# Two banks by turns, an earlier dynamic kernel and a projection among the maxima, ahead of the first attention unit

### Which function is being tuned?

```python
x = x + _L0_conv_ref(_gn(x), ...)   # block 0: convolution whose 3x3 kernel depends on the image
x = x + _L1_conv_ref(_gn(x), ...)   # block 1: attention over 8x8 windows, 8 heads of 16
# _gn: normalise over groups of 4 channels and all points
# block 0
f = relu(Wc @ x + bc)                                    # 128 -> 32 channels
gk1 = relu(mean(x) @ Wc.T + bc); g_kern = gk1 * Wkk + bkk
sk = relu(Wc @ block_max(x) + bc)                        # maxima of 3x3 blocks of 16x16 points
dynW = relu(Wck @ [g_kern, sk] + bck)                    # the dynamic kernel, 32 x 32 x 3 x 3
out = Wf @ (conv3x3(f, dynW) + b_ad) + bf
# block 1: each window attends to its 3x3 neighbour windows (576 keys, those outside masked)
q, k, v = split(x @ w_qkv.T + b_qkv)
out = softmax(q * d**-0.5 @ k9.T, masked) @ v9 @ w_proj.T + b_proj
```

### Which lines change?

In `FIRST`, PN, A and DYN move ahead of the F pieces, and the six QK pieces of the second head group, with QM behind each, move from behind the maxima to places among them (after maximum steps 44, 47, ... 59 of 0 to 63). MT now comes last. Pieces of `FIRST` whose bank is read by ScalarE (or, for the first group's QK, by ScalarE and VectorE) use `misc` and `score[1]` by turns; where the piece before has the same reader, TensorE waits only for the piece before that one. VectorE no longer waits for the first weights and the GpSimd constants before its first statistics; TensorE still does.

```diff
--- before.py
+++ after.py
@@ -269,11 +269,18 @@
     ("close", 0): pieces_of(0, LIVE + ("NP", "P2", "COPY")),
     ("last", 1): pieces_of(1, ("NP", "N0", "N1", "P0", "P1")) + [(END, ("N", BANDS - 1, n)) for n in range(N_PARTS)] + [(END, ("P", BANDS - 1, n)) for n in range(2)],
 }
-FIRST = ([p for _, p in by_slot(stats_first())] + [("XN0", r) for r in range(K)] + [("PN", 0)] + [("F", k) for k in range(CHUNKS)]
-         + [("A", 0), ("A", 1), ("DYN", 0), ("Y", 0), ("Y", 1)] + [("O", n) for n in range(8)] + [("ST", 1, k) for k in range(CHUNKS)]
+
+FIRST = ([p for _, p in by_slot(stats_first())] + [("PN", 0)] + [("XN0", r) for r in range(K)] + [("A", 0), ("A", 1), ("DYN", 0)]
+         + [("F", k) for k in range(CHUNKS)] + [("Y", 0), ("Y", 1)] + [("O", n) for n in range(8)] + [("ST", 1, k) for k in range(CHUNKS)]
          + [("GM", 1), ("GV", 1)] + [("XN1", b) for b in range(BANDS)] + [("READY", 0)] + [("QK", 0, k) for k in range(CHUNKS)]
-         + [("V", 0, k) for k in range(V_STEPS)] + [("MT", 0)]
-         + [p for k in range(CHUNKS) for p in ((("QM", 1, k - 1),) if k else ()) + (("QK", 1, k),)] + [("QM", 1, CHUNKS - 1)])
+         + [("V", 0, k) for k in range(V_STEPS)])
+QK1_FIRST = {N_MAX - 20 + 3 * k: k for k in range(CHUNKS)}
+for _n in range(N_MAX):
+    FIRST.append(("MAX", _n))
+    if _n in QK1_FIRST:
+        _k = QK1_FIRST[_n]
+        FIRST += [("QM", 1, _k - 1), ("QK", 1, _k)] if _k else [("QK", 1, _k)]
+FIRST += [("QM", 1, CHUNKS - 1), ("MT", 0)]
 PIECES = {key: [p for _, p in pieces] for key, pieces in PHASES.items()}
 PIECES["first", 0] = FIRST
 
@@ -299,6 +306,17 @@
         _used += PER_LOOP * LOOPS
     else:
         _used += len(JOBS[_part])
+
+
+
+LEFT_BY = {"A": "act", "F": "act", "Y": "act", "O": "act", "V": "act", "QK0": "dve", "QK1": "act"}
+_engine = lambda p: LEFT_BY.get(p[0] + (str(p[1]) if p[0] == "QK" else ""), "one")
+_jobs = [p for p in FIRST if p[0] in ON_MISC]
+TURNS = {p for q, p in zip(_jobs, _jobs[1:]) if _engine(p) == _engine(q) != "one"}
+
+
+def second_bank(part, piece):
+    return part == "first" and _engine(piece) != "one" and JOBS[part][piece] % 2 == 1
 
 
 def misc(part, it, piece):
@@ -705,9 +723,10 @@
                     return
                 f = a + 1 + g if p[:2] in FRONT_EARLY else a + 1
                 n = misc(part, it, p)
-                t = mp
-                if part != "first" or n > 1:
-                    pe.wait_ge(s_taken, n - 1)
+                t = score[1] if second_bank(part, p) else mp
+                before = n - 2 if part == "first" and p in TURNS else n - 1
+                if before > 0:
+                    pe.wait_ge(s_taken, before)
                 kind = p[0]
                 if kind == "GM":
                     pe.wait_ge(s_mv, 2 * f + p[1] + 1)
@@ -891,9 +910,8 @@
             for p in PIECES["first", 0]:
                 if p[0] == "READY":
                     ready()
-                if p[0] == "MT":
-                    for n in range(N_MAX):
-                        max_step(0, n, 0)
+                if p[0] == "MAX":
+                    max_step(0, p[1], 0)
                 piece(p, "first", 0, -1, 1 if p[0] == "MT" else 0)
             phase("open", 0, 0, 0, 0)
             for i in range(LOOPS):
@@ -1187,8 +1205,6 @@
                 nc.vector.memset(t[:, :], 0.0).then_inc(s_acc, 1)
             nc.vector.memset(max_side[:, :, :, :], 3e38).then_inc(s_side, 1)
             dve.wait_ge(s_side, 1)
-            dve.wait_ge(s_w, LOADED)
-            dve.wait_ge(s_zero, 4)
 
             def ready():
 
@@ -1204,9 +1220,9 @@
             for p in PIECES["first", 0]:
                 if p[0] == "READY":
                     ready()
+                if p[0] == "MAX":
+                    max_step(0, p[1])
                 if p[0] == "MT":
-                    for n in range(N_MAX):
-                        max_step(0, n)
                     place_max(0)
                 piece(p, "first", 0, -1, 1 if p[0] == "MT" else 0)
             phase("open", 0, 0, 0, 0)
```

### What does the profiler show before the change?

The page is one execution under the profiler, slowest core; times in us unless marked ns, Lnnn a source line. Parts: engine busy times, 40 slices in busy tenths (PEclk is TensorE's granted clock), DMA queues, the critical chain, the costliest instruction groups (busy, mean ns, idle before and its releaser), DMA issues.

```text
span 4560.5 us, 252953 instructions
## 1 busy us (share of the span) xinstructions
PE 4139.1 (91%) x115608; PEld 2749.8 (60%) x115608; DVE 3709.4 (81%) x7431; ACT 3222.4 (71%) x6689; POOL 1159.6 (25%) x1484
## 2 busy tenths in 40 slices
PE   4899999999999989999999899999999999999998
PEld 1466666666666656666666666666666666666664
DVE  3788888888888878888888789888889888888874
ACT  1477677777777767677777677777777777776776
POOL 1222222222223222223222222222222222222220
PEclk9799999999999999999999999999999999999999
DMA  2244343343343343432443433443433443433431
GB/s 47 57 95 83 68 91 62 78 94 77 74 91 60 81 94 66 82 76 64 94 91 65 86 68 72 94 79 71 91 64 76 94 84 67 91 64 75 94 62 36
DMA packets 161308, 348.50 MB, mean 76 GB/s; under 512 B 44801, under 2 KB 94593, under 8 KB 156145
## 3 DMA queue, kind: packets, MB, share of 16 engines
q1 hardware_dynamic: 160240, 332.32, 36.3%
HBM read 38.85 MB, written 37.75 MB: 17 GB/s over the span
## 4 chain that ended last, share of the span: by engine, by line
PE 64%; DVE 18%; ACT 7%; issue 6%; DMA 3%; SPq 2%; POOL 0%; ACTq 0%; POOLq 0%; DVEq 0%
PE misc L699 17%; PE mxp L699 17%; PE score L699 16%; PE acc_a L699 9%; DVE block_pair L1129 6%; PE acc_b L699 5%; ACT probs L969 4%; DVE block_side L1129 4%; DMA q_rows<-side_hl 2%; DVE rest L1096 2%; ACT split L935 1%; DMA k_rows<-split 1%; DVE split L1099 1%; ACT v_tok L951 1%; DVE turned L1167 1%
## 5 line engine op out<-in xcount | busy, mean ns | idle before, releaser
L969 ACT ACTIVATE probs<-score 128x512 f32<-128x512 f32 (+2 forms) x5120 | 2568.7, 533 | 796.4 <-PE score L699 722.5
L1129 DVE TENSOR_REDUCE block_pair<-mxp 128x4 f32<-128x512 f32 x3072 | 1912.2, 677 | 315.3 <-PE mxp L699 307.3
L699 PE MATMUL score<-q_rows,k_rows 104*32 104x256 bf16 (+2 forms) x36864 | 1919.1, 271 | 170.9 <-ACT probs L969 82.3
L699 PE MATMUL mxp<-k_rows,q_rows 96*32 96x256 bf16 (+2 forms) x38912 | 1483.5, 260 | 101.1 <-issue 87.2
L699 PEld LDWEIGHTS score<-q_rows,k_rows 104*32 104x32 bf16 x36864 | 964.5, 96 | 938.4 <-ACT probs L969 467.2
L699 PEld LDWEIGHTS mxp<-k_rows,q_rows 96*32 96x32 bf16 x38912 | 939.9, 97 | 296.0 <-issue 127.1
L699 PE MATMUL acc_a<-probs,v_tok 128*17 128x256 f32 (+4 forms) x15360 | 978.7, 336 | 21.9 <-issue 18.0
L1129 DVE TENSOR_REDUCE block_side<-mxp 128x8 f32<-128x512 f32 x1024 | 650.2, 679 | 90.4 <-PE mxp L699 86.9
L699 PEld LDWEIGHTS acc_a<-probs,v_tok 128*17 128x17 f32 x15360 | 423.4, 98 | 187.1 <-issue 83.6
L642 POOL TENSOR_TENSOR split<-rest,split 128x384 bf16<-128x384 f32 x384 | 355.7, 929 | 704.6 <-DVE split L1099 442.2
L699 PE MATMUL acc_b<-probs,v_tok 128*17 128x256 f32 (+2 forms) x8704 | 506.9, 299 | 6.4 <-issue 6.3
(11 more groups left out here) (82 smaller groups left out, 2784.8 us busy)
## 6 DMA issues: line engine op xcount, KB each, us to landing
q_rows<-split SPq DMA_DIRECT2D x256, 216.0 KB, 4.2
k_rows<-split SPq DMA_DIRECT2D x256, 216.0 KB, 4.8
x_in<-in_x SPq DMA_DIRECT2D x32, 1152.0 KB, 7.3
q_rows<-split SPq DMA_DIRECT2D x256, 144.0 KB, 4.8
k_rows<-split SPq DMA_DIRECT2D x256, 144.0 KB, 4.1
out<-x_old SPq DMA_DIRECT2D x96, 384.0 KB, 2.7
v_tok<-v_tok SPq DMA_DIRECT2D x256, 102.0 KB, 3.9
q_rows<-split SPq DMA_DIRECT2D x256, 72.0 KB, 3.2
```

The source lines that it names most:

```text
L699: last = nc.tensor.matmul(o[part, :], lhsT[:, part], rhs, start=start, stop=stop, skip_group_check=True)
L969: nc.scalar.activation(probs[s % 2][:, j, 0:w], score[n % 2][:, 0:w], ACT.Exp).then_inc(s_ex, 1)
L1129: nc.vector.tensor_reduce(dst, src, AX.X, ALU.max).then_inc(s_mr, 1)
```

### How long did it take before?

| what | value |
|---|---|
| time, median of 3 executions | 4560.03 us (4547.85 to 4560.59) |
| the profiled execution's own time, and its span | 4562.34 us, 4560.5 us |
| busy share of TensorE, VectorE, ScalarE, GpSimd | 91%, 81%, 71%, 25% |
| mean granted TensorE clock | 0.981 of full |
| first unit: first scores on TensorE, first exponential on ScalarE | 155.58 us, 158.36 us |

### What happened to the run time?

The edit saved 0.8% of the run time.

| what | before | after |
|---|---|---|
| time, median | 4555.93 us (6 runs, 4546.0 to 4560.59) | 4518.6 us (6 runs, 4508.67 to 4528.32) |
| ratio, 95% interval | | 0.992 (0.9902 to 0.9939) |
| the profiled execution's own time, and its span | 4562.34 us, 4560.5 us | 4528.32 us, 4526.5 us |
| mean granted TensorE clock | 0.981 | 0.982 |

The account below looks back on a forecast made before the run. Before the first exponential a chain through all engines, with nothing overlapping, sets the time. Savings of 3.4 + 16 + 7 + 7 = 33 us give about 4527 us, 0.7% less, range 4513 to 4541.

Parts of the forecast that it names:

- what the stretch ahead of the first unit loses comes off the end: First 158 us, before the first exponential: nothing overlaps there, so savings shorten the whole; the loop behind stays the same.
- the forecast's way to end slower: Loop entered with another alignment or lower granted clock: each of 64 units costs 0.7 us more, 4572 us; slower 0.02.
- Early statistics: Start: first statistics no longer wait for a weight load; group mean moves from 15.1 to 11.8, saving 3.4 us.
- Block 0: F, Y and O pieces ahead of the first projection: turns of banks and the dynamic kernel under F save 16 us.
- The part for the dynamic kernel: In block 0: it runs under F, so most of 6.14 us before Y and the A pieces' 1.3 go; about 6.5.
- The part for the turns: In block 0: alternating banks save 5 x 0.75 and 7 x 0.75 us, with 0.6 for the second Y.
- First group's projection: Projection before the first maxima: 1.50 us work and 1.36 idle per piece; five times about 1.4 saved, 7 us.
- Value projection by turns brings nothing: Turns for V save nothing, because the maxima wait for the row loads, which start at the last split.
- Second group's projection: Moved among the maxima: of 18.8 us behind the transposed maxima about 7 stay; 5 given back; net 7 us.
- TensorE then needs about 2.6 us where VectorE needs 1.8: Among the maxima: three 0.60 us steps per 1.4 us projection; five or six such groups give back 5 us.

### Why was the prediction right, and what was mis-sized?

The forecast was 4527 us, with 4513 to 4541 as the range; the kernel took 4518.6 us, 37.3 less than before, where 33 had been forecast. A second, larger set of 22 executions of the kernel before has its median at 4551.4 us instead of 4555.9, from which the gain would be 32.8 us, so the medians don't tell 33 from 37; the moments in the profiled executions do.

The main cause, outright: ahead of the first attention unit nothing overlaps, and there the change takes away waits of TensorE on the one PSUM bank, and with them part of the time in which TensorE's matmuls run at half rate. With all pieces put back in one bank, and all else of the change kept, the first exponential came at 139.8 us instead of 120.2, and the kernel took 4538.2 us instead of 4518.6. So the two banks carry 19.6 of the 38.2 us by which the first exponential of the changed kernel is early. With one bank, the other 18.6 us split in the trace into 10.0 up to the first maxima, from the dynamic kernel's place ahead of the 1x1 convolution and the earlier statistics, and 8.6 behind them, from the second group's projection among the maxima. With two banks that last place is worth 10.0: with the projection put back behind the maxima the first exponential came at 130.1. The dynamic kernel's place and the statistics were not run apart; the one-bank trace puts 3.1 us on the statistics and 6.8 on the order.

Step by step:

- That what the stretch ahead of the first unit loses comes off the end: right. 38.2 us there, 37.3 in the medians, or 32.8 against the larger set. From there on the profiled executions took 4402 us before and 4406 after, which is 0.07 us for each of the 64 units, where the forecast's way to end slower asked for 0.7.
- Early statistics, 3.4 us: 2.8. The group mean went from 15.13 to 12.34 us; TensorE's own wait for the first weights ended at 12.3 us (12.0 in the one-bank execution), not at 11.8.
- Block 0, 16 us: 17.4 from the group mean to the first projection. The part for the dynamic kernel, forecast at 6.5, held: with all pieces in one bank this stretch was 6.8 us shorter than before. The part for the turns, forecast at 9.6, measured 10.5, but this nearness is luck, the difference of two sizes that the forecast did not have. TensorE's matmuls came to run at about twice the rate (F groups 1.50 to 0.82 us from the fifth on, Y 3.11 to 1.66), and a new wait of 7.3 us for the output weights took most of that back. With these weights loaded first, the stretch took 31.7 us instead of 39.8, the first projection came at 43.7 us instead of 52.1 and the first exponential at 111.6 instead of 120.2; 1.0 us of this was there before the weights were needed. The forecast had no look at when these loads land: in the changed kernel they are issued at about 29 us, behind the loads of block 1.
- First group's projection, 7 us: 7.8. The span from its start to the first maxima fell from 27.3 to 19.4 us. All of it is the two banks: with one it was 27.3 us again. TensorE's groups fell from 1.50 to 0.85 us only in the last two of the six pieces, and TensorE's waits that are left there, 0.25 us before the third and 0.38 before the fifth, are for VectorE.
- Value projection by turns brings nothing: right. TensorE now ends it earlier and waits 5.95 us for the row loads, where it had waited 0.71.
- Second group's projection, 12 us saved behind the maxima and 5 given back in them: the mis-sized term. Behind the transposed maxima 12.8 us were saved, as said, but only 2.4 to 2.7 were given back: the maxima take 42.65 us with the projection among them, 40.22 without. The step that failed was "TensorE then needs about 2.6 us where VectorE needs 1.8". It took the projection at 1.4 us. In the trace it takes 1.5 and 1.4 us in the first two pieces and 0.82 from the third on, so that three maxima and a projection then fit into 1.8 us: VectorE waited 0.64 and 0.37 us near the first two pieces and then no more. The turns have a part in it: with one bank the maxima took 44.5 us, so 4.3 to 4.5 were given back, near the 5 of the forecast. Half of the 2.4 us, 1.2, isn't TensorE at all, but two copies on VectorE (below).

So the sum, 33 us, came within 5 us of the 38.2 at the first exponential because what it left out pulled both ways: TensorE's higher rate and a cheaper insertion on one side, the wait for the output weights on the other.

That the rate is a cause of its own was measured on the kernel before: with spare matmuls put into TensorE's idle time behind the F, O and projection pieces, and every wait kept, O groups fell from 1.19 to 0.69 us and the first exponential came 7.5 us sooner (150.8 us; the kernel took 4540.6 us, ratio 0.9976, interval 0.9956 to 0.9996). Waiting less thus pays twice, once for the wait and once for the matmuls around it; how much of the 19.6 us of the two banks is the one and how much the other was not separated.

### What carries over to other kernels?

In a chain that nothing overlaps, a second bank can remove not only the wait but also some of the slow rate that TensorE has between waits (here F groups of 1.50 us became 0.82): price both, and take matmul durations from a stretch where the same operation runs as closely packed as it will after the change; the busy share alone doesn't tell it (below). When a stage is to end 10 us sooner, look up when each of its operands is loaded; the next wait is likely to be a load queued behind others that are not yet needed. Work that is hidden among steps paced by another engine costs what exceeds that engine's pace, and what the other engines' part of it takes from that engine (here 1.2 of 2.4 us), and the steps with free room are found by comparing the two durations at the rate that will hold there.

### What did the runs show of the hardware?

**The rate of TensorE, and the column for it.** The same projection group took 1.50 us and 0.82 us. This is a window and a line of the kernel before, and two windows of the kernel after (start and end, length, busy us of PE, PEld, DVE, ACT and POOL with counts, granted clock, DMA share, GB/s):

```profile
142.00:158.00 16.00, 8.71 (x60) 1.69 (x56) 3.24 (x7) 8.92 (x18) 10.02 (x11) 0.50 0.02 3
```

```profile
151.62 1.51 PE L699 MATMUL misc<-xn,qk_w 128*32 128x384 f32 x8 [1.17 <-ACT rest L940]
```

```profile
82.00:90.00 8.00, 8.00 (x136) 2.53 (x132) 8.00 (x14) 0.00 (x0) 0.00 (x0) 0.50 0.84 152
102.00:107.00 5.00, 4.51 (x101) 1.86 (x90) 4.93 (x9) 2.95 (x8) 3.66 (x4) 1.00 0.01 3
```

At a granted clock of 0.50, that is 1.2 GHz, the groups take 1.51 us; at 1.00, 2.4 GHz, 0.82. But the column also says 1.00 for the first 100 us of the kernel before, where the same groups take 1.50 us. In the kernel after, the F groups, of the same size, take 1.51 us at 20.94 and 0.82 at 23.28, with the column at 1.00 throughout. So early in these traces the durations tell the rate, and this column doesn't. The rate rose after TensorE had worked with no idle time since 18.38 us, and in the kernel before with spare matmuls after three O pieces in a row. While TensorE waited for the output weights from 29.5 to 36.8 us the column fell: it is 1.00 from 30 to 32 us and 0.50 from 34 to 36. The busy share doesn't tell the rate either: from 82 to 90 us, where VectorE paces the maxima, TensorE is shown busy all the time and the column says 0.50. What the durations show of the first 100 us agrees with the Trainium skill, page "TensorE: Matmul & The Clock Gate", section "What's actually happening", which has the array at half rate by default and lets activity release it.

**VectorE copies beside GpSimd.** The kernel after, at the end of the maxima:

```profile
112.11 0.91 POOL L660 TENSOR_TENSOR split<-rest,split 128x384 bf16<-128x384 f32 x1 [0.62 <-ACT split L977]
...
112.34 0.72 DVE L1162 COPY max_side<-max_sets 128x24 f32<-128x24 f32 x1
...
112.98 0.16 DVE L1163 COPY max_side<-max_sets 64x24 f32<-64x24 f32 x1
113.07 0.91 POOL L647 TENSOR_TENSOR rest<-rest,split 128x384 f32<-128x384 f32 x1
113.15 0.86 DVE L1164 COPY max_side<-max_sets 64x24 f32<-64x24 f32 x1
```

Two copies of 24 elements took 0.72 and 0.86 us. With the projection behind the maxima, and GpSimd idle, they took 0.17 each:

```profile
110.73 0.17 DVE L1160 COPY max_side<-max_sets 128x24 f32<-128x24 f32 x1
110.81 0.16 DVE L1161 COPY max_side<-max_sets 64x24 f32<-64x24 f32 x1
110.99 0.17 DVE L1162 COPY max_side<-max_sets 64x24 f32<-64x24 f32 x1
```

Each slow one ends within 0.04 us of the GpSimd operation that was under way when it began. That is 1.2 us on the path, which moving GpSimd's work into the maxima brought with it. It depends on where the copies fall: with one bank, and the projection still among the maxima, they began as a GpSimd operation ended and took 0.17, 0.16 and 0.18 us. The reductions, which read PSUM, kept their 0.60 us beside the same operations. The Trainium skill, page "SBUF — State Buffer", section "Who interferes with whom", describes one pair of ports that VectorE's copies in their two-port mode and GpSimd's operations take by an exclusive lock for a whole instruction, and counts reductions out. The trace agrees with both in the durations; that these copies ran in that mode, no run here shows.
